# First batch's loads and splits in another order, the first pair's summed weights split ahead of the fourth tile's gelu, and stores issued by SyncE

**Trace summary.** The page is one execution under the profiler, slowest core; times in us unless marked ns, Lnnn a source line. Parts: engine busy times, 40 slices in busy tenths (PEclk is TensorE's granted clock), DMA queues, the critical chain, the costliest instruction groups (busy, mean ns, idle before and its releaser), DMA issues.

```text
span 728.7 us, 11238 instructions
## 1 busy us (share of the span) xinstructions
PE 698.0 (96%) x3659; PEld 596.7 (82%) x3659; DVE 518.0 (71%) x826; ACT 430.5 (59%) x668; POOL 89.6 (12%) x160
## 2 busy tenths in 40 slices
PE   8499999999999999999999999999999999999995
PEld 5398887898888888898888988889887898888884
DVE  4666567976689666895678847797667966688657
ACT  5456656656566665565765657655666656556661
POOL 0020001130010300102001200013001130023002
PEclk9889999999999999999999999999999999999998
DMA  6663335463543734537345463546435363345401
GB/s 206 228 148 116 96 114 193 147 160 116 172 176 127 158 130 146 190 111 173 121 152 188 129 158 103 170 174 151 151 126 192 128 163 119 122 173 146 144 1 58
DMA packets 35206, 105.20 MB, mean 144 GB/s; under 512 B 4082, under 2 KB 6258, under 8 KB 34162
## 3 DMA queue, kind: packets, MB, share of 16 engines
q1 hardware_dynamic: 28050, 88.69, 36.1%
q0 software_dynamic: 6848, 15.73, 10.2%
q10 hardware_dynamic: 288, 0.52, 0.2%
HBM read 96.54 MB, written 8.39 MB: 144 GB/s over the span
## 4 chain that ended last, share of the span: by engine, by line
PE 87%; DVE 4%; ACT 3%; DMA 2%; issue 1%; SPq 1%; POOL 1%; POOLq 0%; ACTq 0%; DVEq 0%
PE row_bank L302 14%; PE row_bank L303 14%; PE row_bank L304 14%; PE h_bank L323 8%; PE h_bank L302 8%; PE h_bank L304 8%; PE h_bank L303 8%; PE h_bank L325 7%; PE h_bank L324 7%; DMA w_raw<-weights_dram 2%; DVE s_low L696 1%; ACT squares L526 1%; ACT s_high L517 1%; ACT hidden L497 1%; DVE result L769 0%
## 5 line engine op out<-in xcount | busy, mean ns | idle before, releaser
L302 PE MATMUL row_bank<-w_high,h_high 128*128 128x512 f32 x504 | 197.0, 391 | 0.0
L303 PE MATMUL row_bank<-w_low,h_high 128*128 128x512 f32 x504 | 196.8, 390 | 0.0
L304 PE MATMUL row_bank<-w_high,h_low 128*128 128x512 f32 x504 | 196.0, 389 | 0.0
L670 DVE TENSOR_TENSOR w_low<-w_raw,w_high 128x1024 fp32r<-128x1024 f32 x122 | 140.8, 1154 | 51.0 <-ACT w_high L489 51.0
L489 ACT CAST w_high<-w_raw 128x1024 fp32r<-128x1024 f32 x122 | 121.2, 994 | 83.5 <-PE row_bank L304 83.5
L676 DVE TENSOR_TENSOR h_low<-hidden,h_high 128x512 fp32r<-128x512 f32 x126 | 87.2, 692 | 77.6 <-ACT h_high L500 77.2
L497 ACT ACTIVATE hidden<-h_bank,bias 128x512 f32<-128x512 f32 x128 | 87.6, 684 | 73.4 <-PE h_bank L304 53.8
L304 PEld LDWEIGHTS row_bank<-w_high,h_low 128*128 128x128 f32 x504 | 94.7, 188 | 20.2
L302 PEld LDWEIGHTS row_bank<-w_high,h_high 128*128 128x128 f32 x504 | 94.8, 188 | 18.3 <-DVE h_low L676 0.5
L303 PEld LDWEIGHTS row_bank<-w_low,h_high 128*128 128x128 f32 x504 | 94.8, 188 | 17.2
L302 PE MATMUL h_bank<-x_high,w_high 128*128 128x512 f32 x240 | 93.5, 390 | 0.6 <-DVE w_low L898 0.6
(11 more groups left out here) (127 smaller groups left out, 1058.2 us busy)
## 6 DMA issues: line engine op xcount, KB each, us to landing
w_raw<-weights_dram SPq DMA_DIRECT2D x124, 512.0 KB, 3.4
x_residual<-x_rows_dram SPq DMA_DIRECT2D x8, 1024.0 KB, 5.9
x_residual<-params_dram POOLq DMA_DIRECT2D x32, 256.0 KB, 6.9
x_raw<-xT_dram SPq DMA_DIRECT2D x30, 256.0 KB, 4.2
out_dram<-result POOLq DMA_DIRECT2D x28, 256.0 KB, 2.5
param<-params_dram SPq DMA_DIRECT2D x8, 512.0 KB, 7.3
w_raw<-weights_dram SPq DMA_DIRECT2D x7, 256.0 KB, 5.1
out_dram<-result SPq DMA_DIRECT2D x4, 256.0 KB, 2.0
```

The lines of the kernel that those rows point to most:

```text
L302: pe.matmul(bank, s_high, m_high, start=first, stop=False)
L303: pe.matmul(bank, s_high, m_low, start=False, stop=False)
L304: return pe.matmul(bank, s_low, m_high, start=False, stop=last)
L670: dve.tensor_tensor(low[:, part], w_raw[:, t % RING, part], as_f32(high[:, part]), ALU.subtract).then_inc(w_split, 1)
```

**Starting point.**

| | before |
|---|---|
| time, median of 3 | 729.22 us (729.04 to 730.83) |
| the profiled execution's own time | 730.49 us |
| its span | 728.7 us, granted TensorE clock 0.986 |
| TensorE matmuls busy | 698.0 us (96%) |
| VectorE busy | 518.0 us (71%) |
| ScalarE busy | 430.5 us (59%) |
| GpSimd busy | 89.6 us (12%) |
| chain that ended last | PE 87%, DVE 4%, ACT 3%, DMA 2% |
| HBM traffic | 96.54 MB read, 8.39 MB written, 144 GB/s over the span |

**Computes.**

```python
h = gelu(einsum('bsh,bhi->bsi', x, Wi[expert]) + bi)        # x (8, 512, 512), Wi (8, 512, 2048), exact gelu
o = einsum('bsi,bih->bsh', h, Wo[expert]) + bo              # Wo (8, 2048, 512)
r = o + x
y = (r - mean(r)) * rsqrt(var(r) + 1e-12) * gamma[expert] + beta[expert]
e = y.reshape(B, N, D // 4, 4)
out = stack([x0 * ct + x1 * st, -x0 * st + x1 * ct, x2 * cp + x3 * sp, -x2 * sp + x3 * cp])
```

**Modification.** Batch 0: `out_order` takes the Wo parts of tiles 0 and 1 in the first step and 2 and 3 in the second; the four `sum_x` steps are spread over two tiles; `high_t` and `low_t` come later; the reduction of the angles and the sines go behind the second pair; the loads of batch 1's x stand at t = 3 instead of t = 1; and TensorE does `add_tile` of tile 2 between the first and the second product of the first pair. All batches: `high_s(b, 0)` and `low_s(b, 0)` stand ahead of tile 3's gelu and of its low part; `sum_x` for the next batch and the late rows of the former batch go to the end of a pair, the rows one pair earlier. The stores of batches 0 to 6 are issued by SyncE between loads instead of by GpSimd.

```diff
-        out_order = ((0,), (1, 2), (3,), ())
+        out_order = ((0, 1), (2, 3), (), ())
...
+            def store(b, s):
+                sp.wait_ge(normalized, SB * b + s + 1)
+                sp.dma_start(out[b, s], result[:, s, :]).then_inc(stored, 16)
...
-                    if t == 1 and not last:
+                    if t == (RING - 1 if is_first(b) else 1) and not last:
                         sp.wait_ge(x_split, KC * (b + 1))
                         sp.wait_ge(x_sums_step, 4 * (b + 1))
                         for k in range(KC):
...
                     load_tile(e, t + RING, t % RING)
+                    if former is not None and t in (4, 6, 10):
+
+                        store(former, (4, 6, 10).index(t))
                 if last:
+                    store(former, SB - 1)
                     return
...
+                if former is not None:
+                    store(former, SB - 1)
...
                 product(upper(q), weights_in(b, t, 0), x_part(0, 0), onto=False).then_inc(first_summed, 1)
+                if is_first(b) and q == 0:
+
+                    add_tile(b, t - LAG)
                 pe.wait_ge(t_split, 2 * (b + 1))
                 pe.wait_ge(s_split, n)
...
                     six_products(b, q)
+                    if is_first(b) and q == 0:
+                        add_tile(b, LAG + 1)
+                        fourth_product(b, q)
+                        continue
...
+                    if t == RING - 1:
+                        high_s(b, 0)
                     activate(b, e, t)
...
-                    if is_first(b) and t == 1:
-                        high_t(b)
                     if t == LAG:
                         high_ahead(b, t + LAG)
-                high_s(b, 0)
-                if is_first(b):
-                    sines()
+                    if is_first(b) and t == LAG:
+                        high_t(b)
                 for q in range(PAIRS):
-                    pair(b, e, q, last)
+                    pair(b, e, q)
+                    if is_first(b) and q == 1:
+                        sines()
...
+                    if is_first(b) and t < LAG:
+                        sum_x(b, range(2 * t, 2 * t + 2))
+                    if t == RING - 1:
+                        if is_first(b):
+                            low_t(b, 0)
+                        low_s(b, 0)
+                        if is_first(b):
+                            low_t(b, 1)
                     low_h(b, t)
                     if t == LAG:
                         sum_weights(b, 0)
                         low_w(b, t + LAG)
-                    if is_first(b):
-                        if t == 0:
-                            sum_x(b)
-                        if t == LAG:
-                            low_t(b, 0)
-                            low_t(b, 1)
-                            reduce_angles()
-                    if t == RING - 1:
-                        low_s(b, 0)
...
-                    {1: (scale_rows, 2), 2: (rotate_rows, 2)}
+                    {0: (scale_rows, 2), 1: (rotate_rows, 2)}
...
-                    if not last:
-                        sum_x(b + 1, range(q, q + 1))
-                    if rows_left and q in late:
-                        step, s = late[q]
-                        step(former, s)
                     upper_right(b, q)
...
                     low_h(b, t + 1)
+                    if not last:
+                        sum_x(b + 1, range(q, q + 1))
+                    if rows_left and q in late:
+                        step, s = late[q]
+                        step(former, s)
+                    if is_first(b) and q == 1:
+                        reduce_angles()
...
-            def finish_rows(b, s):
-
-                make_rstd(b, s)
-                pool.wait_ge(normalized, SB * b + s + 1)
-                pool.dma_start(out[b, s], result[:, s, :]).then_inc(stored, 16)
...
                 if former is not None:
-                    for s in range(SB - 1):
-                        finish_rows(former, s)
+                    for s in range(SB):
+                        make_rstd(former, s)
                 add_bias(b)
-                if former is not None:
-                    finish_rows(former, SB - 1)
```

More of the change, by code:

```diff
@@ L226, in load_tile, with load_batch @@
                 sp.dma_start(w_raw[:, slot, :], weights[e, t]).then_inc(w_landed[slot], 16)
-            def load_batch(b, last=False):
+            def store(b, s):
+                sp.wait_ge(normalized, SB * b + s + 1)
+                sp.dma_start(out[b, s], result[:, s, :]).then_inc(stored, 16)
+            def load_batch(b, former, last=False):
                 if is_first(b):
@@ L284, in _ @@
             sp.dma_start(angle[:], angles.to_broadcast([P, BATCHES * 2])).then_inc(angle_landed, 16)
-            load_batch(0)
+            load_batch(0, None)
             with sp.Fori(1, BATCHES - 1) as b:
-                load_batch(b)
-            load_batch(BATCHES - 1, last=True)
+                load_batch(b, b - 1)
+            load_batch(BATCHES - 1, BATCHES - 2, last=True)
             for s in range(SB):
@@ L527, in square_rows, with pair @@
                                accum_out=square_total[:, s:s + 1]).then_inc(squares_totalled, 1)
-            def pair(b, e, q, last):
+            def pair(b, e, q):
                 t, n = RING + 2 * q, nth(b, q)
```

**Effect.** Faster: a run takes 3.6% less time than it did.

The kernel took 703.3 us (median of 4, 703.01 to 703.71) against 729.21 us for the kernel before (729.04 to 730.83): a ratio of 0.964, 95% interval 0.9624 to 0.9657, or 25.9 us less. The forecast was 712 us with a range of 706 to 720, so the direction was right and the size was not.

A forecast was written before the change was run, and what follows sets the result against it. TensorE was taken to bound the kernel. From 729.2 us, 7.5 for the later batches' waits and 9.7 for batch 0 were subtracted, giving 712 us, range 706 to 720.

The forecast's parts named there:

- Waits of batches 1 to 7: TensorE's s_low waits behind tile 3's gelu; splitting ahead of the gelu gives back seven times 1.1, about 7.5 us.
- "Nearly all that it loses": TensorE's losses inside batches: batch 0's waits of 7.0 and 4.2 us, and seven later s_low waits, 7.8 us together.
- sums at 22 to 23 us, second product at 28.3: Batch 0: with 1 MB of x moved behind tile 6, weight sums at 22 to 23 us, second-product splits at 28.3.
- 10.2 were forecast: Batch 0: of 11.2 us in two TensorE waits, some 1 us stays.
- the 3 us forecast: Batch 0, stretch behind the idle time, clock 0.59: at full clock its small matmuls take about 3 us less.
- About 4 us of new waits: Pairs 1 and 2 of batch 0: tiles 7 to 9 come behind x, residual and parameters, costing about 4 us.
- The 205 GB/s that the forecast used: Batch 0: load rate at which the 1 MB of batch 1's x ahead of tile 5 takes 5 us.
- The stores land on no wait: Stores on SyncE: cost issue slots of about 0.5 us and should land on no wait.
- the tail is untouched: End of the kernel: no change expected.

**Why the forecast had the right direction and too small a size.**

The measured outcome, 26.9 us of span, came from four places. The main cause in batch 0, which gave 12.0 us, is one megabyte of loads: the next batch's x stood ahead of tile 5's weights in SyncE's queue. With those loads alone put back into the kernel after, batch 0 became 10.6 us longer and the kernel took 714.0 us. Moved alone in the kernel before they gave 5.6 us, and the other edits of batch 0 alone 1.5: 5.0 of the 12.0 need both. The main cause in the other batches is that the sums of the first pair's weights were split behind tile 3's gelu: with those splits alone moved ahead in the kernel before, it took 719.7 us, and batches 1 to 7 together became 10.6 us shorter. VectorE's new order inside the pairs gave the other 2.4 of their 13.0 us (with the old order alone put back they grew by 2.3), and the stores on SyncE 1.9 us at the very end.

Step by step:

- *Waits of batches 1 to 7: seven times 1.1 us, 7.5 in all.* Mechanism right, term too small; with the next step this is the largest miss of size. (Seven times 1.1 is 7.7; the sum took 7.5.) Those batches gave 13.0 us. Taking the wait away alone gave 1.50 us in each of batches 1 to 6 and 1.6 in the last. The wait table counts idle time from the end that the profile gives a matmul. But a 128x256 matmul is shown 0.28 us long while the next starts 0.12 us behind its start, so the stop seen in the starts of batch 1, 125.29 to 126.68, is 1.39 us where 0.12 is the pace: 1.27 lost, not 1.11, and the first matmul behind it costs 0.07 more. The rest of the 1.50 is a small stop of 0.15 us before the first pair's fourth product, which went with it. That the end of a matmul is estimated, not observed, stands in the Trainium skill, page "Perfetto Trace Analysis", section "Tensor Engine Instruction (MATMUL, LD_WEIGHTS)"; the overlapping rows of this trace agree.
- *"Nearly all that it loses" is in those two kinds of wait.* This step failed. Stops shorter than the overlap of two matmuls never enter the wait table. In the timeline before, a matmul of the first pair's fourth product (in batch 2) has no wait in brackets and still starts late, behind these two rows of VectorE:

```profile
218.13 0.69 DVE L714 TENSOR_TENSOR x_sums<-x_raw 128x512 f32<-128x512 f32 x1
...
219.94 0.43 DVE L733 TENSOR_TENSOR h_bank<-h_bank,fifth 128x256 f32<-128x256 f32 x1
```

```profile
220.13 0.39 PE L304 MATMUL row_bank<-w_high,h_low 128*128 128x512 f32 x1
220.51 0.36 PE L323 MATMUL h_bank<-t_high,w_high 128*128 128x256 f32 x1
220.70 0.28 PE L324 MATMUL h_bank<-t_low,w_high 128*128 128x256 f32 x1
```

  0.38 us from start to start where 0.23 is the pace, and 0.19 where 0.12 is. It waited for VectorE's sum of the lower right block (219.94 to 220.37), which stood behind work for other batches, such as the sum of the next batch's x. Such stops with those at the next pair's start made 0.4 us in each batch. In the last batch the same stop was 0.83 us, and there the wait table does have it, as a wait that the forecast passed over:

```profile
PE h_bank L323 <- DVE h_bank L733: 0.7, 1, 0.7
```

  With only VectorE's old order put back into the kernel after, batches 1 to 6 grew by 0.24 us each and the last by 0.88 us.
- *Batch 0: sums at 22 to 23 us, second product at 28.3.* Right in kind; both came sooner, at 20.46 and 27.53. The old stops there, 12.5 us from the starts, fell to 0.5: 12.0 us where 10.2 were forecast, partly because the wait table counts too little here as well. The low clock behind them, 0.59 in the window from 31 to 46 us, did go, for about the 3 us forecast: some 33 small matmuls had started 0.21 us apart instead of 0.12, most of them between 37.1 and 43.0 us.
- *About 4 us of new waits because tiles 7 to 9 land late.* Size nearly right, reason wrong. Two new stops cost 3.0 us, and neither waited for a load. One stands before the second pair, behind the splits of that pair's sums and of tile 6 on ScalarE and VectorE, which end too late; why they do was not tested. The other stands before the third pair, behind the sines, which now lie between the pairs. ScalarE's timeline after:

```profile
45.72 1.28 ACT L564 ACT_TABLE_LOAD   x1
48.82 0.22 ACT L564 ACTIVATE sine<-turned 128x16 f32<-128x16 f32 x1 [1.82 <-DVE to_cos L829]
48.94 0.20 ACT L565 ACTIVATE cosine<-to_cos 128x16 f32<-128x16 f32 x1
49.05 0.36 ACT L549 COPY h_bank<-h_bank 128x256 f32<-128x256 f32 x1
```

  The copy that TensorE needs at 49.46 stands behind a table load and a wait of 1.82 us for the angles. The Trainium skill, page "ScalarE: Activation LUTs", section "What ACT_TABLE_LOAD costs", gives 1283 ns for such a load; the 1.28 us here agree. From 14 to 60 us no instruction of VectorE or ScalarE waited for a load. The 205 GB/s that the forecast used is the mean of a stretch of the kernel before in which SyncE issued nothing from 32.7 to 44.1 us, as no slot was free; in the kernel after 22 to 31 us moved 369 GB/s. The margin is small, though: in the profiled execution with VectorE's old order inside the pairs, the second pair's sums did wait 1.43 us for a load, the stop behind them grew from 1.39 to 2.25 us, and 3.4 us at the low clock followed.
- *The stores land on no wait, the tail is untouched.* The first half held: with stores on either engine a batch took 85.5 us. The second failed, a term that the forecast put at nothing without a reason: with the stores alone put back on GpSimd the end was 19.9 us long instead of 18.05, because the program ends only when GpSimd's closing drain has, and that drain took 5.77 us instead of 3.49.

In numbers, 7.5 forecast against 13.0 measured for batches 1 to 7, 9.7 against 12.0 for batch 0, 0 against 1.9 for the end: 17.2 against 26.9. Batch 0's 12.0 is 12.0 of stops, 3 of clock and 3.0 of new stops against them; the forecast's own terms, 10.2, 3 and 4, make 9.2 and not 9.7.

Open: what TensorE's filled gap in batch 0 (tile 2's second-layer share between the first two products) is worth by itself, and which of the two changes of VectorE's order does the most; neither was run alone.

**What to carry to other kernels.**

Read an engine's stops from the distance between the starts of its instructions, not from the wait table alone: matmuls whose shown ends overlap the next start hide stops of up to 0.16 us here, and make the long ones look that much shorter. A prefetch for the next batch that is issued ahead of the tile needed next can delay that tile by its whole transfer: here 1 MB, and the tile was ready 5.35 us sooner without it. The gain of moving it showed in full (12.0 us, not 5.6) only when the work behind the next wait was reordered with it. Count what an engine must finish before the program may end: here a closing drain was on the path 28 us after the engine had issued its last DMA.

**What the runs showed of the hardware.**

- GpSimd's closing drain took 3.491 us with 32 DMAs issued by it, 4.631 with 46 and 5.772 with 60: 81.5 ns a DMA and 0.88 us besides. All runs with 60 showed 5.77 to 5.78 us, and all with 32 3.49 us. With the stores put back on GpSimd the last of its 60 DMAs was issued at 669.5 us, 28 us before the drain began; in the kernel after the last of the 32 was out by 636.2 us, over 60 us before. DMAs issued by SyncE added nothing of that kind: its drain was 7 ns with the stores and without.
- TensorE's granted clock stayed at 1.00 through two stops of 1.4 us in the kernel after. In the profiled execution with VectorE's old order inside the pairs, behind a stop of 2.25 us, the window from 37 to 44 us was granted 0.76, and small matmuls started 0.21 us apart instead of 0.12 between 38.4 and 41.8 us. With batch 1's x loads put back ahead of tile 5's, behind 7 us of idle time, the window from 31 to 37 us was at 0.58, with small matmuls again 0.21 us apart. In the kernel before, 31 to 43 us were granted 0.50, which is the lower of the clock's two levels, 1.2 GHz against 2.4 GHz.
